# A ring of four slots instead of three for the transposed patches of an involution layer

**Trace summary.** The page is one execution under the profiler, slowest core; times in us unless marked ns, Lnnn a source line. Parts: engine busy times, 40 slices in busy tenths (PEclk is TensorE's granted clock), DMA queues, the critical chain, the costliest instruction groups (busy, mean ns, idle before and its releaser), DMA issues. The chain is left out here.

```text
span 3433.3 us, 94679 instructions
## 1 busy us (share of the span) xinstructions
PE 3085.4 (90%) x35984; PEld 2539.3 (74%) x35984; DVE 2397.9 (70%) x4274; ACT 1511.3 (44%) x2549; POOL 1766.2 (51%) x1051
## 2 busy tenths in 40 slices
PE   5999999999999999999994664699879988997998
PEld 4888888888888888888883443488768767886887
DVE  5777777777777777777666772576767776676766
ACT  2112121121211212112113563588878877887887
POOL 3655656565566655655662002355545545554553
PEclk9999999999999999999996776699999999999999
DMA  5002020020210200200006984143533443334432
GB/s 142 19 19 68 19 71 19 19 69 19 53 37 19 69 19 19 71 19 19 19 19 241 357 343 158 50 105 95 139 82 92 110 131 86 88 102 117 109 91 64
DMA packets 132096, 290.92 MB, mean 85 GB/s; under 512 B 28370, under 2 KB 64467, under 8 KB 130771
## 3 DMA queue, kind: packets, MB, share of 16 engines
q1 hardware_dynamic: 112338, 237.76, 24.6%
q10 hardware_dynamic: 18432, 33.56, 2.6%
q0 software_dynamic: 1152, 17.30, 1.2%
HBM read 202.82 MB, written 85.74 MB: 84 GB/s over the span
## 5 line engine op out<-in xcount | busy, mean ns | idle before, releaser
L469 DVE SCALAR_TENSOR_TENSOR prod<-filt,bf,xn 128x512 f32<-128x512 f32 x1024 | 760.7, 748 | 406.9 <-PE filt L531 400.1
L531 PE MATMUL filt<-x_hi,wf_hi 128*128 128x512 f32 x2304 | 903.0, 392 | 4.1 <-POOL x_lo L227 4.1
L531 PE MATMUL filt<-x_hi,wf_lo 128*128 128x512 f32 x2304 | 906.5, 393 | 0.1
L531 PE MATMUL filt<-x_lo,wf_hi 128*128 128x512 f32 x2304 | 899.9, 391 | 0.0
L293 ACT ACTIVATE fu_hi<-fused 128x512 fp32r<-128x512 f32 x128 | 81.0, 632 | 1209.8 <-DVE fused L409 1209.8
L1365 PE MATMUL aps<-r_hi,w2u 128*126 128x352 f32 x1536 | 459.4, 363 | 125.7 <-DVE r_lo L1277 66.3
L245 POOL TENSOR_TENSOR sums<-prod 128x1024 f32<-128x1024 f32 x128 | 308.1, 2407 | 469.1 <-DVE prod L469 469.1
L531 PEld LDWEIGHTS filt<-x_lo,wf_hi 128*128 128x128 f32 x2304 | 433.1, 188 | 98.4
L531 PEld LDWEIGHTS filt<-x_hi,wf_hi 128*128 128x128 f32 x2304 | 433.4, 188 | 96.4 <-issue 5.1
L531 PEld LDWEIGHTS filt<-x_hi,wf_lo 128*128 128x128 f32 x2304 | 433.3, 188 | 93.0
L1218 ACT ACTIVATE cols<-aps,b2u,own 126x352 f32<-126x352 f32 x768 | 442.3, 669 | 77.1 <-DVE cols L1301 76.9
(11 more groups left out here) (139 smaller groups left out, 3670.0 us busy)
## 6 DMA issues: line engine op xcount, KB each, us to landing
xn<-x SPq DMA_DIRECT2D x32, 1024.0 KB, 12.2
y<-ybuf ACTq DMA_DIRECT2D x128, 256.0 KB, 2.0
ys<-y SPq DMA_DIRECT2D x32, 1024.0 KB, 9.6
xs<-x SPq DMA_DIRECT2D x32, 1024.0 KB, 15.7
r<-rb POOLq DMA_DIRECT2D x8, 2112.0 KB, 12.0
r_lo<-r SPq DMA_DIRECT2D x64, 264.0 KB, 4.9
out<-res SPq DMA_DIRECT2D x128, 120.0 KB
xq<-x SPq DMA_DIRECT2D x64, 168.0 KB, 3.2
```

Source lines behind the costliest of these rows:

```text
L469: dve.scalar_tensor_tensor(prod[:, t, k, :].rearrange("p (h w) -> p h w", w=W), filt[:, (t * K0 + k) % RING, :].rearrange("p (h w) -> p h ...
L531: last = pe.matmul(dst, w(t), v(t), start=(n == 0), stop=(n == len(terms) - 1))
```

**Old kernel.**

| | before |
|---|---|
| time, median of 3 runs | 3440.29 us (3435.08 to 3440.68) |
| time of the profiled execution, and its span | 3435.08 us, 3433.3 us |
| PE busy in the span | 3085.4 us (90%) |
| DVE busy | 2397.9 us (70%) |
| ACT busy | 1511.3 us (44%) |
| POOL busy | 1766.2 us (51%) |

**Reference program.**

```python
# layer 1: x = x + involution(group_norm(x))
r = jnp.einsum('bchw,oc->bohw', x, w1) + b1[None, :, None, None]
r = (r - run_mean[None, :, None, None]) * (gamma * inv_std)[None, :, None, None] + beta[None, :, None, None]
r = jax.nn.relu(r)
wm = jnp.einsum('bchw,oc->bohw', r, w2) + b2[None, :, None, None]
wm = wm.reshape(b, G, 1, K * K, h, w)
xu = _unfold(x, K).reshape(b, G, GC, K * K, h, w)
eps = jnp.finfo(xu.dtype).eps
out = (wm * xu + eps).sum(axis=3)
return out.reshape(b, c, h, w)
```

**Change tried.** RING_T goes from 3 to 4. `xt` gets a fourth slot, the slot of row c is c % 4, and what is counted from RING_T moves with it: PE issues the transposes of row 2 behind the last tap and before its wait for the last `cols2`, and those of row c + 3 (before: c + 2) behind the products of row c; DVE does `wrap` for row 3 before the first `add_products`, and later `wrap` for row c + 4 behind row c; ACT's wait before a copy begins with row 4. The two banks of `tps` and of `cps` stay.

```diff
@@ layer1_involution
-        RING_T = 3
+        RING_T = 4
```

**Outcome.** Run time went up by 0.59%.

The changed kernel takes 3456.83 us (median of 5 runs, 3451.97 to 3460.62) against 3435.28 us for the kernel before over all its runs by then. The ratio is 1.0059, with a 95% interval of 1.0044 to 1.0076: it is slower, by about 20 us. The profiled execution is on the high side of its kind, with a span of 3460.8 us against 3433.3 us. In it the involution (from DVE's first instruction there, at 2126.0 us before and 2130.0 us after, to the end) is 23.5 us longer; the 3.9 us ahead of it lie in code that the change does not touch.

The account below looks back on a forecast made before the run. PE was taken to set the pace in the second phase. A net +0.2 us per unit gave +6 us over 32 units, and the three units before new images +2 us; forecast 3447 us, range 3436 to 3459.

Parts of the forecast that it names:

- +6 and +2 us: Whole kernel: +6 us from 0.2 us in each of 32 units, +2 us from the three units before new images.
- the end of the phase: Last products of each unit: the 0.35 us wait goes, and three rows directly following each other cost 0.1 us.
- the units before new images: Three units: first products stand behind PE's wait for copies, up to 3.5 us, instead of beside it; 0.9 us each, together +2 us.
- the transposes of row 2 wait for ACT ahead of the first products: Start of second phase: both tps banks are emptied only behind ACT's last cols2 eviction, so first products start 1.5 us late.
- What is given back: Later products: PE gets 1.0 us back for one row of transposes fewer between them, and the 0.35 us wait goes.
- the last three rows of products: End of second phase: these rows follow each other directly, with two cps banks and two DVE additions each; estimated cost 0.1 us.
- a 0.35 us wait for ACT's last copy: Before the last products in most units: PE's wait, 9.3 us over 27 units, would go with the longer lead.
- +0.2 us: Each unit: sum at the last products, delaying the next unit's first DVE eviction by as much; +6 us over 32 units.
- The other side: Next unit's evictions: if copies and normalisation set their start, ACT finishes 0.3 us earlier, about 3431 us; faster by over 0.2%: 0.13.

**Why the prediction was right, and where its sum fell short.**

The forecast was slower by 7 us, at 3447 us with a range of 3436 to 3459 (its terms, +6 and +2 us, give 8). The time was 3456.83 us, inside the range and near its top, and the difference was about 20 us, nearly three times the forecast. That the time fell inside the range is partly luck: the range was laid around 3440.29 us, the time of the kernel before then, and allowed for at most 19 us over it, while the kernel before took 3435.28 us when both were timed together. The direction and the main mechanism held; two terms of the sum, the end of the phase and the units before new images, account for most of what was missing.

**The main cause: the transposes of row 2 wait for ACT ahead of the first products.** The prediction said that they need the two banks of `tps`, which ACT empties only behind its last `cols2` eviction, and that the first products would therefore start 1.5 us late. The trace shows 1.56 us: 3.14 us behind the transposes of row 1 in the changed kernel, 1.58 us before. With that move alone (row 2's transposes and the `wrap` which they make early, three slots, everything else as before) the kernel took 3449.12 us, 14.6 us over the kernel before (3.3 us of it, in the profile, ahead of the involution), and the ordinary unit 36.78 us, the same as in the changed kernel (36.79) and 0.41 us over the kernel before (36.375). With four slots but the order of before the time was that of before (3432.78 against 3434.73 us), so neither the slot nor the memory that it takes costs. With the two halves of row 2 transposed into PSUM banks that were free, the first products started 0.71 us earlier than in the changed kernel, the unit was 0.70 us shorter, and the time fell from 3456.83 to 3434.87 us. The late start thus explains the whole growth of the ordinary units, 9.6 us over 23 of them. The rest of the loss lies mainly in the units before new images, where the end of the phase decides (below).

**What is given back: right for the row, wrong for the end.** The prediction gave PE 1.0 us back for one row of transposes fewer between the products. It was 1.12 us: 1.88 us for a row of products with transposes, 0.76 us for one without. Start and this term together, 1.56 - 1.12, give 0.44 us, and the ordinary unit grew by 0.42 us (36.793 - 36.375). The 1.12 us are the 0.85 us of the transposes' weight loads and idle time around them: PE's weight loads sit idle for 0.17 us each time that products (32 columns of weights) follow transposes (126 columns), and for 0.07 us the other way round, but not between two rows of products. The Trainium skill, TensorEngine Tiling (Array Packing), section Key Properties, says that a change of tiling mode drains TensorE; the gaps agree with that, though no run here took the change of mode alone.

**The step that failed: the last three rows of products.** The prediction said that a 0.35 us wait for ACT's last copy would go, and that three rows of products in a row would cost 0.1 us. The wait did go, and in the ordinary unit another of the same length took its place: the last row waits for DVE to have added the row two before it, because there are two banks of `cps`. In the weight loads that is 0.49 us of idle time before and 0.47 us after. So the end of the phase gave back nothing, where 0.25 us had been counted as given back, and the unit's +0.2 us became +0.42 us: some 5 us over 23 ordinary units. With the last row sent to a third, free bank, the ordinary unit was 0.47 us shorter and the whole kernel took 3436.95 us, about 20 us less than the changed kernel. That this edit cancels the loss doesn't make the end the cause of the ordinary unit's growth: in that kernel PE's transposes still wait 45.1 us for ACT, as in the changed one. The edit removes a different limit of about the same size, which the kernel before had too, as its wait for ACT's last copy.

**The units before new images were priced at 2 us and cost several times that.** In these units ACT also splits the new `r` between its copies, and waits for its DMA first. Here are the start of the second phase in the kernel before, and then the start and the end in the changed kernel:

```profile
2465.02 1.03 PE L1353 MATMUL tps<-ident,xnq 128*126 128x128 f32 x8
...
2466.61 0.92 PE L1378 MATMUL cps<-cols,xt 126*32 126x48 f32 x64 [0.55 <-ACT cols L1218]
...
2472.61 1.51 PE L1378 MATMUL cps<-cols,xt 126*32 126x48 f32 x64
```

```profile
2474.45 1.03 PE L1353 MATMUL tps<-ident,xnq 128*126 128x128 f32 x8
...
2476.52 0.66 PE L1353 MATMUL tps<-ident,xnq 128*126 128x128 f32 x4 [1.03 <-ACT xt L1208]
...
2479.70 0.50 ACT L1198 ACTIVATE r_hi<-r_lo 128x352 fp32r<-128x352 f32 x1 [3.23 <-DMA r_lo<-r]
...
2480.73 1.11 PE L1353 MATMUL tps<-ident,xnq 128*126 128x128 f32 x4 [3.56 <-ACT xt L1208]
...
2481.78 1.51 PE L1378 MATMUL cps<-cols,xt 126*32 126x48 f32 x64
...
2485.11 1.51 PE L1378 MATMUL cps<-cols,xt 126*32 126x48 f32 x64
...
2502.28 0.93 PE L1378 MATMUL cps<-cols,xt 126*32 126x48 f32 x64 [0.97 <-DVE res L1291]
...
2505.09 0.92 PE L1378 MATMUL cps<-cols,xt 126*32 126x48 f32 x64 [1.88 <-DVE res L1291]
```

The second half of row 2 waits for a copy that stands in ACT's queue behind the split and its DMA, and in the changed kernel the first products wait with it. They start 7.33 us behind the transposes of row 1 (2481.78 - 2474.45). In the kernel before they start after 1.59 us (2466.61 - 2465.02), but the second row of products stands behind the same wait and starts after 7.59 us (2472.61 - 2465.02). So the late start puts one row of products behind the wait, as the prediction said, at 0.9 us. It takes 1.51 us there, since it runs at the lower of the clock's two levels: while PE waited, idle for 3.56 us, the granted clock of TensorE fell to 0.50 (1.2 of 2.4 GHz), and it stays there until 2486.5, with two rows of products in that stretch. In the kernel before it fell in the same way in a wait of 3.46 us and stays at 0.50 until 2475.9, with one row of products in it. No run takes the part of the clock by itself.

The larger part comes at the end, which the prediction did not price for these units. DVE is busy with its own splits there, and the last two rows of products wait 0.97 and 1.88 us for its additions. The six intervals around such units grew from 286.8 to 297.0 us in the profiles. With row 2 and its `wrap` early but the rows at the end still spread out they were 285.1 us, though the start is nearly as late; with the start put right by free banks and the bare rows (rows of products with no transposes between them) left at the end they were 291.8 us; and with the late start left and a free bank at the end, 286.5 us. So the late start alone is made good where the end has slack, the bare rows cost some 5 us without it, and both together 10 us in the changed kernel's profile. These sums move by a microsecond or two between kernels of the same order, so the split is not sharper than that.

**The other side** was that ACT, which finishes earlier, sets the start of the next unit's evictions. It was out: in the changed kernel ACT stands idle for 0.63 us, waiting for DVE's first one, before its own, and ACT's first eviction starts 0.68 us behind DVE's there (2914.22 to 2914.90) as in the kernel before (2933.52 to 2934.20):

```profile
2914.90 7.30 ACT L1218 ACTIVATE cols<-aps,b2u,own 126x352 f32<-126x352 f32 x13 [0.63 <-DVE cols L1301]
```

Taking away both waits, at the start and at the end, made the ordinary unit 35.62 us and the kernel 3415.37 us, 0.9944 of the kernel before (0.9927 to 0.996). The savings of each alone in that unit, 0.70 and 0.47 us, add up.

**What to carry to other kernels.**

A deeper ring lengthens the lead only if each stage ahead of it has a buffer too: here the SBUF ring went from three to four while the two PSUM banks in front of it stayed, so the additional row had to wait for them, ahead of work that had been ready. Fill the lead where the engine would idle anyway or where a bank is free, and look at what the emptier end of the loop will wait for, because rows that lose their filler run into the next short buffer. Price a wait from start to start, or by the weight loads, not by the idle column behind a matmul; and if an experiment moves one part of a change, move with it what the change had moved on the other engines. The gap that returned in each unit is the kind of which the Trainium skill, Perfetto Trace Analysis, section Optimization Strategy, says that it can mean that SBUF or PSUM is too small for the next tile; here it was PSUM, and the runs with other banks show it.

**What was not expected of the hardware.**

The idle column of a matmul understated waits. At the end of the phase in the changed kernel it showed 0.35 us, the weight loads showed 0.47 us, and taking the wait away moved the start of the products by 0.56 us (2.02 us against 1.46 us from start to start). Two rows of products without transposes between them need 0.76 us each in the weight loads, while the matmul records give one such row 0.92 us and two together 1.66 us.

In the units before new images the granted clock of TensorE fell to half in the middle of the phase, in both kernels. It was 0.50 from 2480.0 to 2486.5 in the changed kernel and from 2470.0 to 2475.9 in the kernel before, and had fallen within waits of 3.56 and 3.46 us in which PE did no work; a row of products took 1.51 us there and 0.92 to 0.96 us outside it. In an ordinary unit the clock stayed at 1.00 through the whole second phase (2928 to 2949, and 2911 to 2932 before).
